# First cross-attention of a four-layer block: values taken as the turned, biased keys; the layer norm's turned copy moved from VectorE to ScalarE; and four pipeline steps in a new order on every engine

## Chip, cores and metric

One Trainium2 chip, one of its cores. The metric is the device time of one execution of the program, in microseconds (us). The kernel is one hand-written program that runs on all engines of the core: TensorE (PE in the rows), VectorE (DVE), ScalarE (ACT), GpSimd (POOL) and the DMA queues of SyncE (SP) and ScalarE.

## What is computed

Four residual layers over 16 tiles of 128 tokens with 256 features. Only the first one is touched:

```
# x, ctx: (16, 128, 256); W: (256, 256); b: (256,)
def _L0_xattn_ref(proj_p, proj_q, W, b):            # proj_p = layernorm(x), proj_q = ctx
    trans_q = jnp.einsum('bqh,oh->bqo', proj_q, W) + b
    att_weights = jnp.einsum('bph,bqh->bpq', proj_p, trans_q)
    att_norm = jax.nn.softmax(att_weights, axis=-1)
    att_vec = jnp.einsum('bpq,bqh->bph', att_norm, proj_q)
    out = jax.nn.relu(jnp.einsum('bph,oh->bpo', att_vec, W) + b)
    return out

x = x + jnp.tanh(g_xattn[0]) * _L0_xattn_ref(_layernorm(x), ctx, W, b)
x = x + jnp.tanh(g_ffn[0])   * product_key_ffn(_layernorm(x), ...)      # layer 2
x = x + jnp.tanh(g_xattn[1]) * linear_attention(_layernorm(x), ctx, ...) # layer 3
x = x + jnp.tanh(g_ffn[1])   * routed_experts(_layernorm(x), ...)        # layer 4
```

A row of the softmax sums to one. So `att_norm @ ctx @ W.T + b` is the same as `att_norm @ (ctx @ W.T + b)`, and `ctx @ W.T + b` is `trans_q`, which the kernel holds turned (features on partitions) as the keys `tqs`.

## The kernel before, in words

Each layer is a software pipeline over the 16 tiles. The function `pipeline` calls one step function per engine: `step_a` is the first attention (stage a), `step_b` layer 2, `step_c` layer 3. Step t of stage a works on up to five tiles at once: a branch `if k in live` handles tile t - k. The first steps are written out, the middle ones are a hardware loop of two steps, and the last ones (the drain) are interleaved with the first steps of stage b: drain step, step 0 of b, drain step, step 1 of b, and so on. Within an engine the order of the code is the order of execution; between engines there are only semaphores. `a["xT"]`, `a["sc"]` and so on count finished tiles; `wait(eng, sem, n)` waits until n tiles are finished.

What happens to one tile in stage a, with the lines of the profile:

- SyncE loads the tile `xs` (L370) and the turned context `ctxb` (L372) into one of two buffers. The context of tile t waits until the second reader of the buffer, the value product `vw`, has finished with tile t - 2.
- VectorE: `bn_stats` (L338), `bn_aggr` (L340), variance plus epsilon `ve` (L342). GpSimd: `rstd` (L351). VectorE: `ln_apply` writes `xn` (L346).
- TensorE turns `xn` into bank 0 (`transpose2`, L1085); VectorE copies that to `xT` (L589).
- TensorE computes the turned keys `tq` = W ctxT in bank 1 (L1137); ScalarE adds the bias and writes `tqs` (L933, two instructions).
- TensorE computes the values `vw` = ctx W.T in bank 2, called table_dots in the rows (L1102); ScalarE copies them to `vws` (L915).
- TensorE: scores (L1123). VectorE: their negated row maximum `nmax` (L582). ScalarE: exponential with row sum (L926). TensorE turns `prob` (L1116), ScalarE copies it (L920), TensorE multiplies with the values into `outA` (L1111).
- VectorE: reciprocal of the row sum (L564), `u` = out * rsum + b (L572), relu and gate (L578), sum into `xs` (L586).

Two more things lie in the first steps. TensorE folds two weights of stage b into `simw` (L1095, at t = 3), which ScalarE copies (L905, L906). ScalarE's queue issues four weight transfers of stage b of 1,024 KB each, one per step from t = 2 to t = 5 (L910).

Stage b begins on VectorE with its own `bn_stats` (L634), goes over GpSimd's `scale_and_shift` (L473), ScalarE's `xn` (L992) and `xT` (L971), and then VectorE and GpSimd carry most of it.

Of the kernel before, what the change touches and what calls it, by code (L numbers as in the profile page):

```python
# [78 lines left out]
def build(nc, x, ctxT, rows, cols, w0, wup, wdn, wq, keys, demb, uemb, wkv, wqc, woc,  # L79
# [13 lines left out]
    with ExitStack() as ctx:  # L93
# [76 lines left out]
        r_buf, at3 = carve(region3, at3, 2, D)  # L170
# [150 lines left out]
        a = sems("a", "ve rstd xn xT xTs tq tqs vw vws sc mx ex ri pt pts o u r x")  # L321
# [45 lines left out]
        def _(sp):  # L367
            def load_a(t, q, live):
                wait(sp, ln_bn, t - 1)
                sp.dma_start(x_at(t), x[tile_of(t)].rearrange("a p d -> (a p) d")).then_inc(ld_x[q], 16)  # L370
                wait(sp, a["vw"], t - 1)
# [9 lines left out]
            def load_c(t, q, live):  # L381
                if 0 in live:
                    if isinstance(t, int):
                        sp.wait_ge(a["vw"], T)
                    wait(sp, c["kv"], t - 1)
                    sp.dma_start(ctxb[:, q], ctxT[tile_of(t)].rearrange("a p k n -> (a p) k n")).then_inc(ld_cc[q], 16)
# [16 lines left out]
        def _(pool):  # L403
# [102 lines left out]
            pipeline(pool, T, 5, step_a, then=(5, step_b, LAG_B, (8, step_c, LAG_C, None)))  # L506
# [36 lines left out]
        def _(dve):  # L543

            def step_a(t, q, live):
# [15 lines left out]
                if 3 in live:  # L561
                    s, r = t - 3, 1 - q
                    dve.wait_ge(a["ex"], s + 1)
                    dve.reciprocal(rsum[:, r:r + 1], esum[:, r:r + 1]).then_inc(a["ri"], 1)  # L564
                if 0 in live:
                    dve.wait_ge(ld_x[q], loads(t, q))
                    ln_stats(dve, x_at(t), q, t, a["ve"])
                if 4 in live:
                    s = t - 4
                    dve.wait_ge(a["o"], s + 1)  # L570
                    held(dve, a["ri"], s + 1)
                    dve.scalar_tensor_tensor(out=u_buf[:, q], in0=outA[q][:, 0:D], scalar=rsum[:, q:q + 1],  # L572
                                             in1=r_b0, op0=ALU.mult, op1=ALU.add).then_inc(a["u"], 1)
                if 0 in live:
                    ln_apply(dve, xn[:, q], x_at(t), q, t, a["rstd"], a["xn"])
                if 4 in live:
                    dve.wait_ge(a["u"], s + 1)
                    dve.tensor_scalar(r_buf[:, q], u_buf[:, q], 0.0, gate[:, 0:1], ALU.max, ALU.mult)\  # L578
                       .then_inc(a["r"], 1)
                if 2 in live:  # L580
# [3 lines left out]
                if 4 in live:  # L584
                    dve.wait_ge(a["r"], s + 1)
                    dve.tensor_tensor(x_at(s), x_at(s), r_buf[:, q], ALU.add).then_inc(a["x"], 1)  # L586
                if 1 in live:
                    dve.wait_ge(a["xT"], t)
                    dve.tensor_copy(xT[:, 1 - q].rearrange("p k n -> p (k n)"), banks[0][:, 0:D]).then_inc(a["xTs"], 1)  # L589
# [185 lines left out]
            pipeline(dve, T, 5, step_a, then=(5, step_b, LAG_B, (8, step_c, LAG_C, None)))  # L775
# [114 lines left out]
        def _(act):  # L890
# [7 lines left out]
            def step_a(t, q, live):  # L898
# [3 lines left out]
                if isinstance(t, int) and t == 3:  # L902
# [4 lines left out]
                if isinstance(t, int) and 2 <= t < 6:  # L907

                    dst, src = ((dembs, demb), (wups, wup), (wdns, wdn), (uembs, uemb))[t - 2]
                    act.dma_start(dst, src).then_inc(ld_b, 16)  # L910
                if 2 in live:
                    s = t - 2
                    act.wait_ge(a["vw"], s + 1)
                    wait(act, a["o"], s - 1)
                    act.activation(vws[:, q], banks[2][:, 0:D], ACT.Copy).then_inc(a["vws"], 1)  # L915
                if 3 in live:
# [498 lines left out]
```

## Time and profile before

| what | value |
|---|---|
| median of 3 runs | 705.43 us (702.73 to 706.0) |
| the profiled execution, its own time | 705.3 us |
| its span, first to last instruction | 703.6 us |
| busy share of the span | PE 90%, DVE 75%, POOL 63%, ACT 45% |
| mean granted clock of TensorE | 0.955 |

Stage a takes about the first 65 us of the span. The shares are means over four stages with different limits, so for this change only the rows of the first 100 us matter.

### The profile page before, as it was taken

How to read it: one execution, taken by the hardware profiler on the slowest of the kernel's cores; microseconds unless marked ns; L12 is line 12 of the kernel's file. 1: busy time of each engine (PE TensorE's matmuls, PEld its weight loads, DVE VectorE, ACT ScalarE, POOL GpSimd, SP SyncE). 2: the span in 40 equal slices, each digit the busy share in tenths (PEclk: the TensorE clock that was granted, in tenths of full speed). 3: DMA queues.
4: the chain of work that ended last, by engine and by line, in shares of the span. 5: the costliest groups of instructions: out<-in, count | busy, mean ns of one | idle time of the engine just before them, and what ended most of it. 6: DMA issues, size and time to landing. Idle time of an engine off the chain costs nothing.

```text
span 703.6 us, 13259 instructions
## 1 busy us (share of the span) xinstructions
PE 631.4 (90%) x3588; PEld 524.7 (75%) x3589; DVE 528.4 (75%) x1387; ACT 319.9 (45%) x686; POOL 446.1 (63%) x460
## 2 busy tenths in 40 slices
PE   5799679999999999999889999995449999999993
PEld 5787446777777777776678888884448999999992
DVE  3587999999999999999836898986734545455441
ACT  2344455666666666665434555553012323323230
POOL 2111677999999999999752676767025565656551
PEclk9999889999999999999999999997559999999998
DMA  6623000000000000000007656540101111211110
GB/s 217 238 84 112 1 0 1 1 1 1 0 0 0 0 0 0 0 0 1 0 1 262 210 161 210 162 148 30 63 15 49 47 62 45 58 44 48 55 37 8
DMA packets 19729, 41.73 MB, mean 59 GB/s; under 512 B 4014, under 2 KB 12207, under 8 KB 19057
## 3 DMA queue, kind: packets, MB, share of 16 engines
q1 hardware_dynamic: 14400, 26.24, 11.5%
q0 software_dynamic: 3312, 8.13, 4.0%
q10 hardware_dynamic: 1984, 6.98, 2.8%
q8 instruction: 14, 0.23, 0.1%
q14 instruction: 19, 0.15, 0.1%
HBM read 37.14 MB, written 5.11 MB: 60 GB/s over the span
## 4 chain that ended last, share of the span: by engine, by line
PE 47%; DVE 26%; issue 16%; DMA 6%; POOL 2%; ACT 1%; DVEq 1%; SPq 0%; POOLq 0%; ACTq 0%
PE bank L1359 9%; DVE kept_dots L600 8%; DVE region L605 5%; PE table_dots L1345 5%; DMA region<-tokens,index_in 4%; PE kept_dots L1345 4%; PE table_dots L1203 3%; PE bank L1085 2%; PE kept_dots L1277 2%; PE bank L1137 2%; PE kept_dots L1279 2%; PE table_dots L1288 2%; PE bank L1257 2%; PE bank L1298 2%; PE bank L1266 2%
## 5 line engine op out<-in xcount | busy, mean ns | idle before, releaser
L436 POOL TENSOR_TENSOR region<-region 128x1024 f32<-128x1024 f32 x64 | 124.6, 1960 | 13.0 <-PE bank L1163 13.0
L351 POOL TENSOR_TENSOR rstd<-ve,neg_half 128x1 f32<-128x1 f32 x55 | 30.5, 554 | 100.4 <-DVE ve L342 100.3
L444 POOL TENSOR_TENSOR region<-region 128x1088 f32<-128x1088 f32 x32 | 82.1, 2567 | 11.4 <-ACT region L943 11.4
L943 ACT ACTIVATE region<-region,rz 128x1088 f32<-128x1088 f32 x64 | 76.5, 1199 | 19.3 <-DVE region L605 12.1
L1359 PE MATMUL bank<-region 128*128 x368 | 83.4, 380 | 0.8 <-DVE region L861 0.8
L600 DVE SCALAR_TENSOR_TENSOR kept_dots<-region,table_dots 128x1024 f32<-128x1024 f32 x64 | 81.6, 1275 | 1.7 <-issue 1.5
L1154 PEld LDWEIGHTS bank<-xT,region 128*128 128x128 f32 x512 | 65.1, 201 | 19.6 <-issue 9.5
L605 DVE TENSOR_TENSOR region<-kept_dots,region 128x1024 f32<-128x1024 f32 x64 | 77.3, 1208 | 0.0
L1154 PE MATMUL bank<-xT,region 128*128 128x128 f32 x512 | 66.1, 285 | 10.6 <-ACT region L949 7.4
L1359 PEld LDWEIGHTS bank<-region 128*128 128x128 f32 x368 | 68.1, 190 | 9.5 <-issue 1.2
L515 POOL DMA_INDIRECT region<-tokens,index_in x23 | 34.8, 1512 | 60.4 <-DVE region L871 38.2
L1071 ACT ACTIVATE region<-table_dots,region 128x128 f32<-128x128 f32 x96 | 27.4, 369 | 84.7 <-PE table_dots L1345 84.7
L1203 PE MATMUL table_dots<-region,xT 128*128 128x512 f32 x128 | 60.7, 618 | 5.1 <-DVE kept_dots L600 3.8
L1146 PE MATMUL bank<-region 128*128 128x256 f32 x256 | 61.9, 385 | 2.1 <-DVE xs L698 2.1
L1170 PE MATMUL bank<-region 128*128 128x256 f32 x256 | 57.9, 379 | 0.0
L1146 PEld LDWEIGHTS bank<-region 128*128 128x128 f32 x256 | 47.2, 194 | 8.0 <-DVE xs L698 2.7
L1170 PEld LDWEIGHTS bank<-region 128*128 128x128 f32 x256 | 47.4, 190 | 5.8
L955 ACT ACTIVATE region<-bank 128x512 f32<-128x512 f32 x32 | 19.1, 596 | 68.8 <-PE bank L1163 68.8
L1071 ACT ACTIVATE region<-kept_dots,region 128x128 f32<-128x128 f32 x88 | 25.2, 369 | 52.3 <-PE kept_dots L1345 52.3
L1203 PEld LDWEIGHTS table_dots<-region,xT 128*128 128x128 f32 x128 | 23.6, 195 | 32.6 <-issue 23.9
L1345 PEld LDWEIGHTS table_dots<-xT,region 128*128 128x128 f32 x384 | 46.0, 197 | 2.4 <-DVE xT L881 1.8
L1345 PE MATMUL table_dots<-xT,region 128*128 128x128 f32 x384 | 46.3, 280 | 1.4 <-DVE xT L881 1.4
(198 smaller groups left out, 1382.1 us busy)
## 6 DMA issues: line engine op xcount, KB each, us to landing
region<-in_w SPq DMA_DIRECT2D x32, 512.0 KB, 4.8
ctxb<-in_ctxT SPq DMA_DIRECT2D x32, 128.0 KB, 2.1
xs<-in_x SPq DMA_DIRECT2D x16, 128.0 KB, 2.1
tokens<-xs SPq DMA_DIRECT2D x16, 128.0 KB, 4.5
region<-in_demb ACTq DMA_DIRECT2D x1, 1024.0 KB, 4.9
region<-in_wup ACTq DMA_DIRECT2D x1, 1024.0 KB, 4.8
region<-in_wdn ACTq DMA_DIRECT2D x1, 1024.0 KB, 5.6
region<-in_uemb ACTq DMA_DIRECT2D x1, 1024.0 KB, 4.9
```

What stands on the lines that cost most here:

```text
L436: pool.tensor_tensor(score[:, r, h, 0:HID].rearrange("p (a b) -> p a b", b=NK), simE[:, r, h, 0:NX].unsqueeze(2).to_broadcast([P, NX, NK]) ...
L444: pool.tensor_tensor(score[:, q, h + 1], score[:, q, h], score[:, q, h + 1], ALU.add)\
L600: dve.scalar_tensor_tensor(out=kept_dots[:, :], in0=score[:, r, h, 0:HID], scalar=top[:, r, h, TOP - 1:TOP], in1=table_dots[:, :], op0=ALU ...
L605: dve.tensor_tensor(score[:, r, h, 0:HID], kept_dots[:, :], score[:, r, h, 0:HID], ALU.mult)\
L943: act.activation(score[:, q, h], score[:, q, h], ACT.Silu, scale=rz[:, q, h:h + 1])\
L1071: last = act.activation(hTd[:, r, m * P:(m + 1) * P], banks[2 + 2 * r + g][:, (m % 4) * P:(m % 4 + 1) * P], ACT.Relu, bias=b1s[:, bass.ds( ...
L1146: last = pe.matmul(y_b, hT[:, r, m * P:(m + 1) * P], wdns[:, m], start=(m == 0), stop=False)
L1154: last = pe.matmul(up_b[:, m * P:(m + 1) * P], wups[:, k, (4 * g + m) * P:(4 * g + m + 1) * P], xT[:, q, k], start=(k == 0), stop=(k == KC ...
L1170: last = pe.matmul(y_b, pickT[:, q, m * P:(m + 1) * P], uembs[:, m], start=False, stop=(m == IC - 1))
L1203: last = pe.matmul(banks[2 + g], xT[:, q, k], dembs[:, k, g * BANK:(g + 1) * BANK], start=(k == 0), stop=(k == KC - 1))
L1345: last = pe.matmul(banks[2 + 2 * r + g][:, m * P:(m + 1) * P], w1_slot[r][:, k, (4 * g + m) * P:(4 * g + m + 1) * P], xT[:, r, k], start=( ...
L1359: last = pe.matmul(banks[6][:, 0:D], hTd[:, q, m * P:(m + 1) * P], w2s[:, bass.ds(e, 1), m].rearrange("p a n -> p (a n)"), start=(m == 0), ...
```

## The change

Values: the product `vw` (two matmuls of 256 columns) goes. TensorE turns the biased keys `tqs` back instead (`vt`, two transposes of 128 columns) and ScalarE copies them as before; the bias then comes with the values, so VectorE's three last operations (`u`, relu and gate, sum) become two. The copy of the turned `xn` moves from VectorE (L589) to ScalarE. The steps are put in a new order on every engine, and the pipeline of stage a has four steps instead of five: `tq` of a tile runs one step earlier, the transpose of `prob` one step earlier, the output one step earlier. The context buffer is free once `tq` has read it. `simw` is made at t = 1 and copied at t = 2, and the four weight transfers are issued two and two at t = 2 and t = 3.

```diff
@@ SyncE
-                wait(sp, a["vw"], t - 1)
+                wait(sp, a["tq"], t - 1)
@@ VectorE, step_a: new order (A0..A3 = tile t .. tile t-3; s = t-3, r = 1-q)
+                if A0:
+                    dve.wait_ge(ld_x[q], loads(t, q))
+                    dve.bn_stats(stats[:, q, :], x_at(t)).then_inc(ln_bn, 1)
+                if A1:
+                    wait(dve, a["xT"], t - 2)
+                    ln_apply(dve, xn[:, r], x_at(t - 1), r, t - 1, a["rstd"], a["xn"])
+                if A3:
                     dve.wait_ge(a["ex"], s + 1)
+                    wait(dve, a["u"], s - 1)
                     dve.reciprocal(rsum[:, r:r + 1], esum[:, r:r + 1]).then_inc(a["ri"], 1)
+                if A0:
+                    wait(dve, a["xn"], t - 1)
+                    held(dve, ln_bn, t + 1)
+                    dve.bn_aggr(mv[:, q, :], stats[:, q, :]).then_inc(ln_ag, 1)
+                if A2:
                     dve.wait_ge(a["sc"], t - 1)
+                    wait(dve, a["ex"], t - 3)
                     dve.tensor_reduce(nmax[:, q:q + 1], scoresA[q][:, 0:P], AX.X, ALU.max, negate=True)
-                    dve.scalar_tensor_tensor(out=u_buf[:, q], in0=outA[q][:, 0:D], scalar=rsum[:, q:q + 1],
-                                             in1=r_b0, op0=ALU.mult, op1=ALU.add).then_inc(a["u"], 1)
-                    dve.tensor_scalar(r_buf[:, q], u_buf[:, q], 0.0, gate[:, 0:1], ALU.max, ALU.mult)
-                    dve.tensor_tensor(x_at(s), x_at(s), r_buf[:, q], ALU.add).then_inc(a["x"], 1)
+                if A3:
+                    dve.wait_ge(a["o"], s + 1)
+                    wait(dve, a["x"], s - 1)
+                    dve.tensor_scalar(u_buf[:, r], outA[r][:, 0:D], 0.0, rsum[:, r:r + 1], ALU.max, ALU.mult)
+                if A0:
+                    dve.tensor_scalar(ve[:, q:q + 1], mv[:, q, 1:2], EPS_LN, None, ALU.add).then_inc(a["ve"], 1)
+                if A3:
+                    dve.scalar_tensor_tensor(out=x_at(s), in0=u_buf[:, r], scalar=gate[:, 0:1], in1=x_at(s),
+                                             op0=ALU.mult, op1=ALU.add).then_inc(a["x"], 1)
-                if 1 in live:
-                    dve.tensor_copy(xT[:, 1 - q].rearrange("p k n -> p (k n)"), banks[0][:, 0:D]).then_inc(a["xTs"], 1)
@@ ScalarE, step_a: order now probT(t-3), tqs(t-1), exp(t-2), xT(t-1), vws(t-2)
-                if isinstance(t, int) and 2 <= t < 6:
-                    act.dma_start(dst, src).then_inc(ld_b, 16)
+                if isinstance(t, int) and 2 <= t < 4:
+                    for dst, src in (((dembs, demb), (wups, wup)), ((wdns, wdn), (uembs, uemb)))[t - 2]:
+                        act.dma_start(dst, src).then_inc(ld_b, 16)
+                if 1 in live:
+                    act.wait_ge(a["xT"], t)
+                    wait(act, a["sc"], t - 2)
+                    act.activation(xT[:, r].rearrange("p k n -> p (k n)"), banks[0][:, 0:D], ACT.Copy).then_inc(a["xTs"], 1)
@@ TensorE, step_a: order now scores(t-2), vt(t-2), out(t-3), xT(t-1), tq(t), prob(t-2)
-                    for k in range(KC):
-                        last = pe.matmul(banks[2][:, 0:D], ctxb[:, q, k], w0s[:, k], start=(k == 0), stop=(k == KC - 1))
-                    last.then_inc(a["vw"], 1)
+                    wait(pe, a["vws"], s)
+                    transpose2(banks[2], tqs[:, q].rearrange("p k n -> p (k n)"), a["vt"])
+                if 0 in live:
+                    pe.wait_ge(ld_ca[q], loads(t, q))
+                    wait(pe, a["tqs"], t)
+...
+                if 2 in live:
+                    pe.wait_ge(a["ex"], s + 1)
+                    wait(pe, a["pts"], s)
+                    pe.transpose(banks[5][:, 0:P], prob[:, q], ident[:, :]).then_inc(a["pt"], 1)
@@ every engine
-            pipeline(eng, T, 5, step_a, ...)
+            pipeline(eng, T, 4, step_a, ...)
```

On TensorE, the first of the two steps in the loop of stage a, before:

```order
L1102 MATMUL table_dots<-region,ctxb 128x256 x2
L1106 REGISTER_ALU
L76 REGISTER_ALU
L1111 MATMUL bank<-region 128x256
L1116 MATMUL kept_dots<-ident,region 128x128
L1119 REGISTER_ALU
L1123 MATMUL table_dots<-region,xT 128x128 x2
L1128 REGISTER_ALU
L1085 MATMUL bank<-ident,xn 128x128 x2
L1133 ISA
L1137 MATMUL bank<-ctxb,region 128x128 x4
```

And now, the same half of the loop:

```order
L1110 MATMUL table_dots<-region,xT 128x128 x2
L76 REGISTER_ALU
L1091 MATMUL table_dots<-ident,region 128x128 x2
L1121 MATMUL bank<-region 128x256
L1123 REGISTER_ALU
L1091 MATMUL bank<-ident,xn 128x128 x2
L1127 ISA
L1131 MATMUL bank<-ctxb,region 128x128 x4
L1137 MATMUL kept_dots<-ident,region 128x128
```

The scores stand first, the two wide matmuls of the values have become two narrow transposes right behind the scores, and the transpose of `prob` (kept_dots<-ident) stands last, behind `tq`.

On VectorE, the second of the two steps in the loop, before:

```order
L564 RECIPROCAL rsum<-esum 128x1
L338 ISA
L338 BN_STATS stats<-xs 128x6
L297 REGISTER_ALU
L340 BN_AGGR mv<-stats 128x2
L342 TENSOR_SCALAR ve<-mv 128x1
L572 SCALAR_TENSOR_TENSOR region<-bank,rsum,rowb 128x256
L346 TENSOR_SCALAR xn<-xs,mv,rstd 128x256
L578 TENSOR_SCALAR region<-region,gate 128x256
L582 TENSOR_REDUCE nmax<-kept_dots 128x1
L586 ISA
L586 TENSOR_TENSOR xs<-xs,region 128x256
```

Behind it stands `L589 COPY xT<-bank 128x256`, the last instruction of the step. The same half now:

```order
L564 ISA
L564 BN_STATS stats<-xs 128x6
L345 TENSOR_SCALAR xn<-xs,mv,rstd 128x256
L571 RECIPROCAL rsum<-esum 128x1
L296 REGISTER_ALU
L575 BN_AGGR mv<-stats 128x2
L579 TENSOR_REDUCE nmax<-kept_dots 128x1
L585 TENSOR_SCALAR region<-bank,rsum 128x256
L589 TENSOR_SCALAR ve<-mv 128x1
L592 ISA
L592 SCALAR_TENSOR_TENSOR xs<-region,gate,xs 128x256
```

Two operations of 256 elements are gone, and `ve`, whose result GpSimd needs, now lies a whole `bn_stats` ahead of the `xn` that uses `rstd`.

On ScalarE, the written-out steps t = 2 and t = 3 now, up to the keys of t = 3:

```order
L905 ACTIVATE gate<-rowb 128x4
L909 ACTIVATE region<-bank 128x512
L910 ACTIVATE region<-bank 128x512
L914 DMA region<-in_demb 128x2048
L914 DMA region<-in_wup 128x2048
L924 ACTIVATE region<-bank,colb 128x128 x2
L931 ACTIVATE region,esum<-table_dots,nmax 128x128
L936 ACTIVATE xT<-bank 128x256
L941 ACTIVATE region<-table_dots 128x256
L914 DMA region<-in_wdn 128x2048
L914 DMA region<-in_uemb 128x2048
```

Before, the copies of `simw` stood in step t = 3, and one transfer each in the steps 2 to 5.

## Rows read from the trace of the kernel before

**Rows 1.** Stretches: us, then busy us (count) per engine, PEclk, DMA share, GB/s.

```profile
20.00:24.00 4.00, 2.74 (x17) 2.00 (x15) 0.65 (x3) 0.16 (x1) 0.00 (x0) 1.00 0.99 387
24.00:28.00 4.00, 1.71 (x7) 1.45 (x8) 3.46 (x13) 1.42 (x6) 1.09 (x2) 0.77 0.42 127
50.00:62.00 12.00, 11.95 (x82) 10.51 (x81) 10.56 (x38) 5.31 (x22) 2.19 (x4) 1.00 0.26 76
80.00:100.00 20.00, 14.28 (x53) 9.06 (x52) 18.20 (x39) 10.98 (x13) 11.14 (x9) 0.83 0.00 0
```

**Rows 2.** The chain that ended last, one step of stage a: start, us, what.

```profile
53.34 0.68 PE kept_dots L1123 x4
54.02 0.22 PE bank L1085 x2
54.24 0.89 PE bank L1137 x8
55.13 0.87 PE table_dots L1102 x4
56.00 0.43 PE bank L1111 x2
56.43 0.11 PE kept_dots L1116
```

**Rows 3.** Timeline, VectorE's step and the TensorE load that waits: start, duration, instruction.

```profile
52.87 0.15 DVE L564 RECIPROCAL rsum<-esum 128x1 f32<-128x1 f32 x1
...
53.31 0.52 PEld L1123 LDWEIGHTS kept_dots<-region,xT 128*128 128x128 f32 x4 [0.34 <-DVE xT L589]
...
53.86 0.48 DVE L572 SCALAR_TENSOR_TENSOR region<-bank,rsum,rowb 128x256 f32<-128x256 f32 x1
...
54.53 0.41 DVE L346 TENSOR_SCALAR xn<-xs,mv,rstd 128x256 f32 x1 [0.18 <-POOL rstd L351]
...
54.85 0.35 DVE L578 TENSOR_SCALAR region<-region,gate 128x256 f32<-128x256 f32 x1
...
55.12 0.28 DVE L582 TENSOR_REDUCE nmax<-kept_dots 128x1 f32<-128x128 f32 x1
...
55.69 0.42 DVE L589 COPY xT<-bank 128x256 f32<-128x256 f32 x1
...
56.02 0.15 DVE L564 RECIPROCAL rsum<-esum 128x1 f32<-128x1 f32 x1
```

**Rows 4.** The chain again: TensorE's first keys, unwaited scores, a copy on ScalarE.

```profile
7.20 0.66 PE bank L1085 x2
7.87 1.72 PE bank L1137 x8
...
31.30 0.45 PE table_dots L1123 x4
...
68.10 0.40 ACT xT L971
```

**Rows 5.** Timeline, TensorE's wait behind the fifth load of `xs`.

```profile
26.20 0.47 PE L1116 MATMUL kept_dots<-ident,region 128*128 128x128 f32 x1 [2.78 <-ACT region L926]
```

**Rows 6.** All loads of `xs`; then issues of 15.9 to 24.1 us: KB, median us.

```profile
DMA to landing us min/median/max: 1.9/2.1/5.7
...
ctxb<-in_ctxT SPq DMA_DIRECT2D x3, 128.0 KB, 4.3
```

**Rows 7.** Timeline, keys of tiles 7 and 15, then stage b's ramp.

```profile
34.77 1.06 PE L1137 MATMUL bank<-ctxb,region 128*128 128x128 f32 x8
...
60.48 1.06 PE L1137 MATMUL bank<-ctxb,region 128*128 128x128 f32 x8
...
64.66 0.42 DVE L634 BATCH_NORM_STATS2 stats<-xs 128x6 f32<-128x256 f32 x1
...
90.58 0.46 DVE L572 SCALAR_TENSOR_TENSOR region<-bank,rsum,rowb 128x256 f32<-128x256 f32 x1
...
91.81 1.22 DVE L605 TENSOR_TENSOR region<-kept_dots,region 128x1024 f32<-128x1024 f32 x1
```

More of the change, by code:

```diff
@@ L560, in step_a @@
                     dve.memset(same_expert[:, :].rearrange("p (e t) -> p e t", e=E)[:, :, 0], 0.0)
-                if 3 in live:
-                    s, r = t - 3, 1 - q
+                A0, A1, A2, A3 = (k in live for k in range(4))
+                s, r = t - 3, 1 - q
+                if A0:
[4 more added lines that the diff above has]
+                    ln_apply(dve, xn[:, r], x_at(t - 1), r, t - 1, a["rstd"], a["xn"])
@@ L928, in step_a @@
                 if 1 in live:
-                    s, r = t - 1, 1 - q
-                    act.wait_ge(a["tq"], s + 1)
-                    wait(act, a["sc"], s - 1)
-                    for k in range(KC):
-                        last = act.activation(tqs[:, r, k], banks[1][:, k * P:(k + 1) * P], ACT.Identity,
-                                              bias=colb[:, k:k + 1])
-                    last.then_inc(a["tqs"], 1)
+                    act.wait_ge(a["xT"], t)
+                    wait(act, a["sc"], t - 2)
+                    act.activation(xT[:, r].rearrange("p k n -> p (k n)"), banks[0][:, 0:D], ACT.Copy)\
+                       .then_inc(a["xTs"], 1)
+                if 2 in live:
+                    act.wait_ge(a["vt"], s + 1)
+                    wait(act, a["o"], s - 1)
+                    act.activation(vws[:, q], banks[2][:, 0:D], ACT.Copy).then_inc(a["vws"], 1)
             def silu(p, q, h):
@@ L1089, in step_a @@
             def step_a(t, q, live):
-                if isinstance(t, int) and t == 3:
+                if isinstance(t, int) and t == 1:
                     pe.wait_ge(ld_keys, 48)
@@ L1097, in step_a @@
                     last.then_inc(simw_mm, 1)
+                s, p, r = t - 2, t - 3, 1 - q
                 if 2 in live:
-                    s = t - 2
-                    wait(pe, a["vws"], s)
-                    for k in range(KC):
-                        last = pe.matmul(banks[2][:, 0:D], ctxb[:, q, k], w0s[:, k], start=(k == 0), stop=(k == KC - 1))
-                    last.then_inc(a["vw"], 1)
-                if 4 in live:
-                    s = t - 4
-                    pe.wait_ge(a["pts"], s + 1)
-                    pe.wait_ge(a["vws"], s + 1)
-                    if isinstance(t, int) and s < 2:
-                        pe.wait_ge(simw_done, 2)
-                    wait(pe, a["u"], s - 1)
-                    pe.matmul(outA[q][:, 0:D], probT[:, q], vws[:, q], start=True, stop=True).then_inc(a["o"], 1)
-                if 3 in live:
-                    s, r = t - 3, 1 - q
-                    pe.wait_ge(a["ex"], s + 1)
-                    wait(pe, a["pts"], s)
-                    pe.transpose(banks[5][:, 0:P], prob[:, r], ident[:, :]).then_inc(a["pt"], 1)
-                if 2 in live:
-                    s = t - 2
                     pe.wait_ge(a["xTs"], s + 1)
```

79 lines of the change are left out of this document (34 added, 45 removed).

## The prediction

> **What bounds the kernel now.** I read the page for the shares, then the stretches, then the chain and the timeline of one step. The shares of the page mislead here: TensorE is busy nearly all of the stretch from 50 to 62 us, at the full granted clock, and VectorE 10.56 of 12 us [rows 1]. One step of stage a takes (60.48 - 34.77) / 8 = 3.21 us, by the start of the key product of tile 7 and of tile 15 [rows 7]. In the chain every piece of a step is TensorE's: 0.68 + 0.22 + 0.89 + 0.87 + 0.43 + 0.11 = 3.20 us [rows 2]. But the 0.68 of the scores is 0.45 where nothing is waited for [rows 4], and the 0.23 more is a wait: the load of `xT` for the scores stands until VectorE's last operation, L589, is done [rows 3]. VectorE's own step, from one reciprocal to the next, is 56.02 - 52.87 = 3.15 us [rows 3]. So there are two nearly equal bounds: TensorE with 2.97 us of work, and VectorE with a row of operations of 3.15 us at whose end TensorE waits. A change must lower both, and this one does.
>
> Before tile 4 something else bounds: from 20 to 24 us the DMA engines are full (share 0.99, 387 GB/s) and VectorE nearly idle [rows 1], after which TensorE stood 2.78 us for the exponential [rows 5].
>
> **The steady step, TensorE.** Removed: the value product, 0.87. Added: two transposes, which cost what L1085's two cost, 0.22 [rows 2]. The step becomes 0.45 + 0.22 + 0.43 + 0.22 + 0.89 + 0.11 = 2.32 us (scores, `vt`, out, `xT`, `tq`, `prob`).
>
> **VectorE.** From the 3.15 go: the copy L589 with 56.02 - 55.69 = 0.33, the gate operation L578 with 55.12 - 54.85 = 0.27, and the wait for `rstd`: from `u` to `xn` it is 54.53 - 53.86 = 0.67 now, where an operation of this size takes 0.33 of issue, so 0.34 less [rows 3]. That wait is gone because a sum, a `bn_stats` and a loop's register work now lie between `ve` and `xn`. What is left is 3.15 - 0.94 = 2.21 us. The two new operations on `u` and `xs` were not in the trace; I take them like the old ones (bounds 0.35 and 0.48 each [rows 3]), which is plus or minus 0.1 per step.
>
> **ScalarE** had 5.31 of 12 us [rows 1], 1.42 per step; with the copy of 0.40 (the same copy, L971, in stage b [rows 4]) it is 1.8. Three engines stay below 2.4, so TensorE is the bound if no loop of waits is longer.
>
> **The waits, walked through one step** (0 is where TensorE starts the scores; a result lands 0.16 after the chain's piece, as 1.06 to 0.89 for `tq` [rows 2, 7]). Scores land at 0.61; maximum 0.28, exponential and its sum some 0.56, two handovers of 0.05: about 1.6, and `prob` is turned only at 2.21. Its copy (at most 0.40) is ready at 2.9, wanted by out at 2.4 + 0.67 = 3.07. Out lands at 1.26; then on VectorE `u` 0.48, the sum 0.43, `bn_stats` 0.42, `xn` 0.41 and some 0.2 between: 3.2, wanted by the turn of `xn` at 2.4 + 1.10 = 3.5. The smallest slack is 0.2 to 0.3 us, so a step of 2.32 grows by small gaps only. I take 2.45; bounds 2.32 and, if slacks of this size turn into waits twice a step, 2.8.
>
> **The start.** TensorE begins with `tq` of tile 0, once the weights are there, at 7.2, where the first turn stood [rows 4]; at the slow pace of that moment it takes 1.72 [rows 4], until 8.9. Then `simw`, 16 records at the same 0.215 each, 3.4 us, until 12.3; the turn of tile 0 and `tq` of tile 1 until 13.5. ScalarE issues the first two weight transfers after its copies of `simw`, at about 13.5, the other two near 16. They are 4.2 MB, and with some 0.7 MB of loads beside them 4.9 MB, at 387 GB/s 12.7 us, and a good 1 us for the first bytes: the queues are full until 27.5. In that time a context load lands in 4.3 us; over the whole stage the median of the loads of `xs`, which are as large, is 2.1 [rows 6]. The context of tile t leaves when `tq` of t - 2 has ended: 0.4 to issue, 4.3 to land, 0.9 for `tq`, so 5.6 us for two tiles. From 13.5 that gives the ends of `tq` of tiles 3, 5 and 7: 19.1, 24.7, 30.3. Its start for tile 7 is then 29.4; I take 30.0, since `simw` and the table load of ScalarE leave no room to begin earlier. Before it was 34.77 [rows 7]: **4.8 us won**. Bounds: with the longest load of the trace, 5.7 [rows 6], until 27.5, it starts at 32; with no starved load, 13.5 + 6 x 2.45 - 0.9 = 27.3. So 2.8 to 7.5.
>
> On how the weight transfers treat the loads: the loads that shared the queues with two of them took 4.3 at the median [rows 6]; four could make it worse. The Trainium skill (DMA: Bandwidth & Descriptors, Queues, rings and completion order) says that each DMA engine goes round between the queue rows that have work, a packet at a time; by it the depth of ScalarE's row would not matter and the number above stands, without it the third rival below does.
>
> **Steady part.** Tiles 7 to 15 are 8 steps: 8 x (3.21 - 2.45) = **6.1 us** (bounds 7.1 and 3.3).
>
> **Handover.** Stage b's first `bn_stats` came 64.66 - 60.48 = 4.18 after `tq` of tile 15 began [rows 7]. Now: 0.89 + 0.11 to the end of step 15, then out lands at 1.26, `u` and sum with 1.0: 3.3. **0.9 us.**
>
> **Ramp of stage b.** The drain has one step less. In the fourth interleaved step VectorE spends 91.81 - 90.58 = 1.23 us on `u`, gate and sum of the last tile [rows 7], while it is busy 18.2 of 20 us [rows 1]. That is gone: **1.2 us** (0, if another engine holds the ramp there).
>
> The sum is 4.8 + 6.1 + 0.9 + 1.2 = 13.0 us. From the profiled execution's own 705.3 us (1.7 above its span; the median is 705.43, so both are the same) that gives 692.3, which I give as 692.5. All of it lies on the chain: the chain goes from stage a straight into stage b, and the loads of stages b and c (the four transfers are over at 27.5, wanted after 50) hide behind stage a.
>
> **Rivals.** First, **a loop of waits holds the step.** For: slacks of 0.2 to 0.3 us in three loops, and before, too, the step was 0.24 above TensorE's own work. Against: before, VectorE had no slack at all, now it has 0.2. A step of 2.8 gives 692.3 + 2.8 = 695; one of 3.2, VectorE and TensorE taking turns, 698.4.
>
> Second, **bunched transfers starve the loads.** Four in the queue instead of one or two; if a load waits 8 us for its turn, two tiles take 9.3, `tq` of tile 7 starts at 35 and the start wins nothing: 692.3 + 4.8 = 697.1.
>
> Third, **slower: TensorE's clock falls.** The new order leaves TensorE short gaps in every step and longer ones until 27.5. After the wait of 2.78 us the granted clock was 0.77, and with TensorE busy 14.28 of 20 us it was 0.83 [rows 1, 5], so part of the time at 1.2 instead of 2.4 GHz. At 1.2 GHz a step is 2 x 2.32 = 4.64: eight of them cost 8 x (4.64 - 3.21) = 11.4 more than before, and against the other 6.9 won that is 709.8. It decides from an average step of 3.21 + 6.9 / 8 = 4.07, that is with three quarters of the steps at the low clock. Against it: 2.32 of 2.45 us busy, and 20 to 24 us, busy 2.74 of 4, still had 1.00 [rows 1]. The Trainium skill (TensorE: Matmul & The Clock Gate, A second HAM failure mode: psum-queue depth-cycling) describes this: short idles between groups of matmuls, as a kernel goes round its PSUM banks, let the clock swing. This case's rows at 50 to 62 us go round the banks in the same way and show 1.00.
>
> Fourth, **it is given back.** Stage b could meet its own limit so early that a prompter stage a only makes it wait, e.g. in GpSimd's products; about 703. Against: no row between the two stages shows an engine waiting for anything but the chain.
>
> **Chances.** As forecast, 689 to 696: 0.70. Loop of waits: 0.13, bunched transfers 0.09, given back 0.05, clock 0.03. The bounds of the terms together give 705.3 - (7.5 + 7.1 + 0.9 + 1.2) = 688.6 and 705.3 - (2.8 + 3.3 + 0.5) = 698.7; that takes in most of the first two rivals, so the range is 688.5 to 699. A measurement of this kernel tells about 0.5%, 3.5 us, from no change: faster 0.92 (the first three cases), same 0.05, slower 0.03.
>
> **What would show it.** In the profile after: the start of successive `tq` 2.4 to 2.5 us apart from about 30 us on; no wait of TensorE's scores for `xT`; no wait of `xn` for `rstd`; `tq` of tile 7 near 30 and of tile 15 near 49.6; stage b's first `bn_stats` near 53; the stretch after it the same, less 1.2 us. The prediction is wrong if the scores' load waits for ScalarE's copy of `xT` (ScalarE has five operations in a fixed order, and this one stands behind the exponential), if the granted clock falls below 0.9 between 15 and 50 us, or if the context loads land in 6 us and more.

## The result, and the profile after

| | before | changed |
|---|---|---|
| median | 705.58 us (17 runs) | 700.6 us (17 runs) |
| ratio, 95% interval | 1 | 0.9939 [0.9925, 0.9953] |
| profiled execution, span | 703.6 us | 698.1 us |

The change is 0.6% faster, some 4.3 us by the ratio; forecast were 13 us and 692.5, so the time lies outside the range of 688.5 to 699. Every execution compared below was a fast one but for one of the ten of the run e6_wide, which took 3,336 us without a known cause and is left out of its ratio.

First the steady step. The chain of the changed kernel, one step of stage a (start, us, what), answers to [rows 2]:

```profile
51.69 0.11 PE kept_dots L1137
51.80 0.45 PE kept_dots L1110 x4
52.25 0.22 PE table_dots L1091 x2
52.47 0.43 PE bank L1121 x2
52.90 0.22 PE bank L1091 x2
53.12 0.89 PE bank L1131 x8
```

It is the forecast step, piece for piece: 2.32 us, and no piece holds a wait. The hardware loop holds two steps; the other one is the same but for its scores, which take 0.68 or 0.70 here, since the load of their weights begins some 0.23 us late, for which the trace names no engine ("issue"). That makes 2.43 on the average. The stretch of 36 to 50 us has TensorE busy all of it at the full granted clock, VectorE 11.97 and ScalarE 10.74 of 14:

```profile
36.00:50.00 14.00, 14.00 (x112) 12.82 (x112) 11.97 (x45) 10.74 (x42) 3.29 (x6) 1.00 0.37 107
```

Then the start. In the timeline TensorE comes to the keys of tile 3 and waits for their context. The stretches beside it have the queues full, and the granted clock is 0.79 and 0.78 from 20 us on (they answer to [rows 1]). The last line is the landing time of all context loads of stage a (compare 5.1 us at most before):

```profile
16.86 0.38 PE L1091 MATMUL bank<-ident,xn 128*128 128x128 f32 x2
21.35 1.19 PE L1131 MATMUL bank<-ctxb,region 128*128 128x128 f32 x8 [4.10 <-DMA ctxb<-in_ctxT]
...
26.18 1.16 PE L1131 MATMUL bank<-ctxb,region 128*128 128x128 f32 x8 [0.38 <-DMA ctxb<-in_ctxT]
```

```profile
16.00:20.00 4.00, 1.25 (x10) 0.90 (x8) 1.30 (x4) 1.85 (x7) 0.79 (x1) 1.00 1.02 425
20.00:24.00 4.00, 2.65 (x16) 2.65 (x17) 0.00 (x0) 0.79 (x3) 0.00 (x0) 0.79 1.03 426
24.00:28.00 4.00, 3.39 (x21) 2.27 (x20) 3.17 (x13) 1.52 (x7) 0.55 (x1) 0.78 0.60 220
```

```profile
DMA to landing us min/median/max: 2.0/2.1/10.3
```

The context of tile 3 left at 13.46 and was used at 21.35: 7.9 us. That of tile 4 left at 15.85 and took 10.3 us, and TensorE began its keys as it landed, at 26.18. From there on the steps have their steady length, so these two loads set the start.

The issues around them show what they stood behind (first the start of each issue, then KB and us from issue to landing; ACTq is ScalarE's queue, SPq SyncE's, L371 the context):

```profile
12.99 0.45 ACTq L914 DMA_DIRECT2D region<-in_wup  x1
13.46 0.33 SPq L371 DMA_DIRECT2D ctxb<-in_ctxT  x1
...
14.77 0.52 ACTq L914 DMA_DIRECT2D region<-in_uemb  x1
...
15.85 0.33 SPq L371 DMA_DIRECT2D ctxb<-in_ctxT  x1
```

```profile
region<-in_wup ACTq DMA_DIRECT2D x1, 1024.0 KB, 7.2
...
region<-in_uemb ACTq DMA_DIRECT2D x1, 1024.0 KB, 11.1
```

The last transfer issued ahead of the context of tile 3 landed at 12.99 + 7.2 = 20.2, the one ahead of tile 4's at 14.77 + 11.1 = 25.9. Each of the two loads came 0.2 to 1.2 us behind the last transfer that had been issued before it, although it stood in another queue.

Then the seam between stage a and stage b, in the timeline (L998 is stage b's `xn`, L919 the copy of the turned `prob`, L1121 the output, L1212 stage b's similarity product):

```profile
56.33 0.42 DVE L638 BATCH_NORM_STATS2 stats<-xs 128x6 f32<-128x256 f32 x1
...
58.51 0.60 ACT L998 ACTIVATE xn<-xs,shift,rstd 128x256 f32<-128x256 f32 x1 [2.37 <-POOL shift L476]
59.01 0.26 ACT L919 ACTIVATE region<-kept_dots 128x128 f32<-128x128 f32 x1
...
59.32 0.70 PE L1121 MATMUL bank<-region 128*128 128x256 f32 x2 [2.48 <-ACT region L919]
...
61.19 3.78 PE L1212 MATMUL bank<-region,xT 128*128 128x512 f32 x4 [0.53 <-ACT xT L977]
...
68.52 1.22 PE L1121 MATMUL bank<-region 128*128 128x256 f32 x2 [3.55 <-ACT region L919]
```

ScalarE's queue holds the copy of `prob` of tile 14 behind stage b's first `xn`, which waits for GpSimd. TensorE needs that copy for its next output and stands 2.48 us; so again 3.55 us for tile 15. The similarity product behind the first of these waits takes 3.78 us, where before it took 1.98:

```profile
68.54 1.98 PE L1214 MATMUL bank<-region,xT 128*128 128x512 f32 x4 [0.56 <-ACT xT L971]
```

The granted clock of the changed kernel was 0.50 there, the lower of its two levels:

```profile
60.00:70.00 10.00, 5.91 (x13) 2.73 (x12) 3.89 (x15) 1.77 (x4) 3.29 (x5) 0.50 0.00 1
```

**One mistake of mine in the labels.** The keys at 34.77 and 60.48 in [rows 7] are those of tiles 6 and 14, not 7 and 15. Counted right, tile 7 stood at 37.91 and tile 15 at 63.65. The step of 3.21 us is not touched by it, and the sum hardly: the start term was then a forecast of 7.9 instead of 4.8, and the handover one of 1.0 to 3.3, a loss of 2.3, instead of a gain of 0.9. Computing the keys one step earlier brings them away from stage b's first operation by one step. With the labels right the ledger is this, as leads over the kernel before (us):

| term | forecast | measured | from |
|---|---|---|---|
| start, to the keys of tile 7 | 7.9 | 4.4 | 37.91 - 33.48 |
| steady, 8 steps | 6.1 | 6.3 | step 2.43 instead of 3.22 |
| handover to stage b | -2.3 | -2.4 | 8.33 lead at 56.33 |
| stage b's first steps | +1.2 | -1.5 | 6.85 lead from the fifth tile on |
| layer 3 | 0 | 0.0 | 6.81 at its last reciprocal |
| layer 4 | 0 | -1.3 | 5.5 at the end |
| sum | 12.9 | 5.5 | |

"Measured" is the difference of the two profiled executions. 7.4 us are missing: 3.5 at the start, 2.7 at the seam, 1.3 in the last layer.

### The profile page after: what moved, and what is told of

It is laid out like the page before. It is cut to its first block, busy times and chain, and to the rows that moved or that the text cites. A ratio compares the mean times of both kernels' runs of the same rounds, so it can differ in the third digit from the quotient of the medians.

```text
span 698.1 us, 13267 instructions
## 1 busy us (share of the span) xinstructions
PE 624.3 (89%) x3556; PEld 518.9 (74%) x3557; DVE 514.1 (74%) x1355; ACT 323.8 (46%) x702; POOL 445.9 (64%) x460
## 4 chain that ended last, share of the span: by engine, by line
PE 46%; DVE 27%; issue 16%; DMA 7%; POOL 2%; DVEq 1%; ACT 1%; SPq 0%; POOLq 0%; ACTq 0%
PE bank L1357 9%; DVE kept_dots L604 8%; DVE region L609 6%; PE table_dots L1343 5%; DMA region<-tokens,index_in 4%; PE kept_dots L1343 4%; PE table_dots L1201 3%; PE bank L1091 2%; PE kept_dots L1275 2%; DMA ctxb<-in_ctxT 2%; PE bank L1131 2%; PE kept_dots L1277 2%; PE table_dots L1286 2%; PE bank L1255 2%; PE bank L1296 2%
## 5 line engine op out<-in xcount | busy, mean ns | idle before, releaser
L1077 ACT ACTIVATE region<-table_dots,region 128x128 f32<-128x128 f32 x96 | 27.4, 368 | 86.5 <-PE table_dots L1343 86.5
L1201 PE MATMUL table_dots<-region,xT 128*128 128x512 f32 x128 | 59.2, 605 | 3.8 <-DVE kept_dots L604 2.6
L1343 PEld LDWEIGHTS table_dots<-xT,region 128*128 128x128 f32 x384 | 47.5, 202 | 2.4 <-DVE xT L885 1.8
L1343 PE MATMUL table_dots<-xT,region 128*128 128x128 f32 x384 | 47.7, 285 | 1.4 <-DVE xT L885 1.4
L1201 PEld LDWEIGHTS table_dots<-region,xT 128*128 128x128 f32 x128 | 23.2, 191 | 30.5 <-issue 23.0
## 6 DMA issues: line engine op xcount, KB each, us to landing
region<-in_uemb ACTq DMA_DIRECT2D x1, 1024.0 KB, 11.1
```

What stands on the lines that cost most here:

```text
L1077: last = act.activation(hTd[:, r, m * P:(m + 1) * P], banks[2 + 2 * r + g][:, (m % 4) * P:(m % 4 + 1) * P], ACT.Relu, bias=b1s[:, bass.ds( ...
L1201: last = pe.matmul(banks[2 + g], xT[:, q, k], dembs[:, k, g * BANK:(g + 1) * BANK], start=(k == 0), stop=(k == KC - 1))
L1343: last = pe.matmul(banks[2 + 2 * r + g][:, m * P:(m + 1) * P], w1_slot[r][:, k, (4 * g + m) * P:(4 * g + m + 1) * P], xT[:, r, k], start=( ...
```

## The experiments

Times of the profiles, in us: start of the keys of tiles 7 and 15, stage b's first statistics, the last reciprocal of layer 3. The ratio is to the kernel before, measured beside it, so compare ratios and not medians. "Changed" is the kernel of the change; after_again is the same kernel once more.

| run | median | ratio, 95% | keys 7 | keys 15 | stage b | layer 3 |
|---|---|---|---|---|---|---|
| before | 705.58 | 1 | 37.9 | 63.7 | 64.7 | 478.9 |
| changed | 700.6 | 0.9939 [0.9925, 0.9953] | 33.5 | 53.0 | 56.3 | 472.1 |
| after_again | 701.26 | 0.9933 [0.9907, 0.9958] | 32.9 | 52.5 | 55.9 | 473.0 |
| e1_spread | 701.27 | 0.9946 [0.9926, 0.9965] | 30.5 | 50.0 | 53.4 | 470.2 |
| e11_spread_again | 701.55 | 0.9949 [0.9934, 0.9965] | 33.6 | 53.1 | 56.5 | 472.7 |
| e2_late | 698.45 | 0.9904 [0.9883, 0.9926] | 27.4 | 50.1 | 53.5 | 470.6 |
| e10_behind_only | 694.77 | 0.9857 [0.9838, 0.9875] | 26.3 | 46.0 | 51.0 | 466.7 |
| e3_actlag | 696.2 | 0.9875 [0.9847, 0.9903] | 35.4 | 54.9 | 58.2 | 469.0 |
| e4_late_actlag | 693.28 | 0.9841 [0.9814, 0.9869] | 28.1 | 49.8 | 53.2 | 465.5 |
| e8_behind_loads | 692.67 | 0.9807 [0.9778, 0.9836] | 26.0 | 45.7 | 50.6 | 466.1 |
| e9_early | 694.71 | 0.9853 [0.9827, 0.988] | 31.2 | 50.9 | 54.3 | 466.4 |
| e5_xt_dve | 707.61 | 1.0023 [1.0003, 1.0043] | 33.8 | 58.5 | 62.9 | 480.1 |
| e6_wide | 707.39 | 1.0022 [0.9998, 1.0045] | 38.4 | 63.9 | 68.2 | 481.2 |
| e7_before_bunched | 706.97 | 1.0012 [0.9991, 1.0034] | 37.5 | 63.1 | 64.1 | 480.3 |

**The start: spread transfers.**

```diff
-                if isinstance(t, int) and 2 <= t < 4:
+                if isinstance(t, int) and t in (2, 3, 4, 5):
-                    for dst, src in (((dembs, demb), (wups, wup)), ((wdns, wdn), (uembs, uemb)))[t - 2]:
-                        act.dma_start(dst, src).then_inc(ld_b, 16)
+                    dst, src = ((dembs, demb), (wups, wup), (wdns, wdn), (uembs, uemb))[(2, 3, 4, 5).index(t)]
+                    act.dma_start(dst, src).then_inc(ld_b, 16)
...
-            pipeline(act, T, 4, step_a, then=(5, step_b, LAG_B, (8, step_c, LAG_C, None)))
+            pipeline(act, T, 4, step_a, 6, then=(5, step_b, LAG_B, (8, step_c, LAG_C, None)))
```

The 6 makes ScalarE write out six steps, so that t is a number in all four.

> The changed kernel with its four weight transfers issued one per step at t = 2, 3, 4, 5 as before the change (ScalarE writes out six steps). Theory 1 (the bunched transfers starve the loads at the start): the context load of tile 3, which took 7.9 us from issue to TensorE's use, lands in about 5; the key product of tile 7 starts near 31.5 instead of 33.5, and the kernel is 2 us faster than the changed one, near 698.5. Rival (the sheer bytes bound the start, however they are issued): tile 7 starts at 33.5 again and the time is that of the changed kernel, 700.6.

> The run e1_spread once more: in the profile it was 3.0 us ahead of the changed kernel at tile 7 and 1.9 to 2.9 at the end of layer 3, in the timed runs it was not ahead. If the profile is right: 698 to 699. If the timed runs are right: 700 to 701.5, and spreading over the steps 2 to 5 is worth less than a timed run can tell.

The first profile was 3 us ahead at tile 7, the second not at all (33.6). The timed runs of both say 0.995, as the changed kernel. The longest context load was 6.1 and 7.0 us instead of 10.3, and yet it is not worth anything that a timed run tells: more loads now stand behind a transfer, each for a shorter time. A single profile does not decide here, since three with the same start (changed, after_again, e3_actlag) have tile 7 between 32.9 and 35.4. Bunching as such is not the cause: theory 1 in this form fell.

**Later transfers**, steps 5, 7, 9, 11 (the same edit with other numbers):

> The changed kernel with the four weight transfers issued one every second step, at t = 5, 7, 9 and 11, so that none lies in the queues before tile 5. Theory 1: no load waits longer than about 4 us, the step is 2.4 to 2.5 us from tile 2 on, the key product of tile 7 starts at 13.5 + 6 x 2.45 - 0.9 = 27.3, and the kernel is some 6 us faster than the changed one: 694.5. Rival (something else in the first steps, the latency of the loads behind SyncE's own queue, or the clock): tile 7 starts at 31 or later and less than 2.5 us are won.

Until tile 7 it went as predicted at first: 27.4, where 27.3 was written. But then the step that each transfer met took 2.8 to 4.3 us instead of 2.43, and at tile 15 it is 2.8 us ahead of the changed kernel instead of 6. In time it is 0.35% faster, some 2.5 us where 6 were expected. So each transfer of 1,024 KB beside the loads costs about a microsecond, wherever between tiles 5 and 12 it lies.

**Transfers behind the last load of stage a:**

```diff
@@ ScalarE, step_a
-                if isinstance(t, int) and 2 <= t < 4:
...
+                if isinstance(t, int) and t == T:
+                    act.wait_ge(ld_x[1], 8 * T)
+                    act.wait_ge(ld_ca[1], 8 * T)
+                    for n, (dst, src) in enumerate(((wups, wup), (dembs, demb), (wdns, wdn), (uembs, uemb))):
+                        act.dma_start(dst, src).then_inc(ld_b if n < 2 else ld_b2, 16)
@@ TensorE, step_b
                 if isinstance(t, int) and t == 1:
-                    pe.wait_ge(ld_b, 64)
...
+                if isinstance(t, int) and t == 3:
+                    pe.wait_ge(ld_b2, 32)
                 if isinstance(t, int) and t == 2:
+                    pe.wait_ge(ld_b, 32)
```

TensorE's wait for the weights is split and moved to where it first uses each pair.

> The changed kernel with the weight transfers issued behind the loads of tile 15, and ScalarE's order at the seam as in the changed kernel. Theory 1 (the start term failed by the transfers alone): the start and the steady steps run as predicted, tile 7 near 27 and tile 15 near 46.5, 6 us or more ahead of the changed kernel at stage b's first statistics, and TensorE waits 2 us and more in the seam again. In time 3 to 6 us faster than the changed one, since the last runs showed that stage b's first steps can give back up to 4 us at the low clock: 695 to 697.5. Rival (all is given back): 699 or more.

In the stretches of this kernel TensorE is hardly ever short of work from 24 to 48 us (23.75 of 24) and the queues are a third full; the transfers then fill them from 48 to 60:

```profile
24.00:48.00 24.00, 23.75 (x188) 21.68 (x186) 20.27 (x78) 17.14 (x67) 5.48 (x10) 1.00 0.32 90
48.00:56.00 8.00, 3.59 (x17) 2.42 (x18) 3.16 (x11) 3.56 (x13) 0.89 (x3) 0.92 0.98 400
56.00:60.00 4.00, 3.45 (x4) 0.84 (x3) 0.91 (x3) 0.00 (x0) 0.00 (x0) 0.50 1.01 420
```

Keys of tile 7 at 26.3 and of tile 15 at 46.0: 7 us ahead of the changed kernel, 5.3 at stage b's statistics, and 694.8 us, with an interval that lies clear of the changed kernel's. The four transfers beside the loads were the whole loss of the start, and more than the 3.5 us that were missing there, since my forecast had allowed for part of it. The new place has a price of its own: the issues stand ahead of ScalarE's copy of the turned `prob` in its queue and hold it for 1.85 us, for which TensorE waits 1.34, so from the keys of tile 15 to stage b's first statistics it takes 5.0 us instead of 3.4.

**The old kernel with bunched transfers** (the new issue code, at t = 2 and 3, put into the kernel before):

> The kernel before with only the issue of the four weight transfers changed to two and two at t = 2 and t = 3. Theory 1 (bunching starves the loads): a context load takes 8 us or more instead of 5.1 at most, TensorE's first steps end later, but the last transfer is over by about 30 us too, so 1 to 3 us slower than before. Rival (bytes alone count, or the old start hides it): within 0.7 us of before.

A context load then takes up to 7.2 us, and the time is that of before, 1.0012: the rival. Here too the slow loads landed with the transfers issued ahead of them (16.19 + 7.2 = 23.4 behind 15.72 + 7.6 = 23.3). Why it costs nothing is argued and not shown: with a step of 3.2 us the loads have more slack, and the start of that kernel waits in any case.

**The seam.** ScalarE's steps of stage b begin one drain step later; nothing else:

```diff
-            pipeline(act, T, 4, step_a, then=(5, step_b, LAG_B, (8, step_c, LAG_C, None)))
+            pipeline(act, T, 4, step_a, then=(5, step_b, 1, (8, step_c, LAG_C, None)))
```

> The changed kernel with only ScalarE's order at the seam of the two stages changed: ScalarE's steps of stage b begin one drain step later, so that the copies of the turned prob of tiles 14 and 15 stand ahead of stage b's first two xn. Theory 2 (in the seam TensorE waits for ScalarE's copy of prob behind stage b's xn, 2.48 us and 3.55 us, and drops to the low clock): the out product of tile 14 starts near 56.7 instead of 59.3, that of tile 15 right behind stage b's first similarity product, the similarity product of stage b takes 2.0 instead of 3.8 us, and the kernel is 2.5 to 3.5 us faster than the changed one: 697.5. Rival (the seam is set by VectorE and GpSimd, scale_and_shift ahead of xn): less than 0.8 us faster, 700.

In the timeline of this kernel (L998 and L919 as above), the copy of `prob` of tile 14 stands ahead of `xn`, the output follows at once, and the similarity product takes 2.81 us:

```profile
57.93 0.28 ACT L919 ACTIVATE region<-kept_dots 128x128 f32<-128x128 f32 x1
...
58.59 0.60 PE L1121 MATMUL bank<-region 128*128 128x256 f32 x2
...
61.10 0.60 ACT L998 ACTIVATE xn<-xs,shift,rstd 128x256 f32<-128x256 f32 x1 [0.83 <-POOL shift L476]
...
61.84 0.41 PE L1091 MATMUL bank<-ident,xn 128*128 128x128 f32 x2 [1.46 <-ACT xn L998]
...
62.78 2.81 PE L1212 MATMUL bank<-region,xT 128*128 128x512 f32 x4 [0.53 <-ACT xT L977]
65.39 1.06 PE L1121 MATMUL bank<-region 128*128 128x256 f32 x2
```

The output of tile 15 is right behind it: no wait of 3.55 us. It starts 65.39 - 58.24 = 7.2 us after stage b's first statistics; in the changed kernel it was 68.52 - 56.33 = 12.2. Ahead of the product TensorE still waits, 0.86 us for `prob` and 1.46 for `xn`. From stage b's first statistics to the last reciprocal of layer 3 it takes 410.8 us; the changed kernel takes 415.7, the kernel before 414.2. The ratio 0.9875 is 0.6% below that of the changed kernel, some 4 us, more than the 2.5 to 3.5 expected. Theory 2 stands for the waits. For the clock it does not: the product took 2.81 us, not 2.0, and in the three runs below with the same order at the seam it took 3.78 again.

**Both together**, the transfers at t = 5, 7, 9, 11 and the order at the seam:

> Both edits of the two runs before: late weight transfers, and ScalarE's stage b one drain step later. Theories 1 and 2 together: 6 and 3 us add up, near 691.5, a version faster than both kernels and about the predicted time. Rival: the gains overlap, or the clock takes one back: 694 or more.

Measured side by side, the edit at the seam takes 698.45 to 693.28, 5.2 us. Both edits give 11.2 us over the kernel before, near the predicted time; the expectation, 691.5, was 1.8 lower, because the late transfers did not give their 6.

**The order at the seam, with the transfers behind the last load (e8) and at the very start (e9):**

> The changed kernel with ScalarE's order at the seam as in the run e3_actlag, and with all four weight transfers issued only when the loads of tile 15 have landed (first drain step of ScalarE, the two that stage b needs first ahead; TensorE waits for them at its first use instead of before stage b). Theory 1 (each weight transfer beside the context loads costs the loads' time, wherever in stage a it lies: 4.4 us in all when spread, 6.6 us when bunched): no context load takes over 2.5 us after tile 3, the step is 2.43 us from tile 2 on, the key product of tile 7 starts at 27.3 and that of tile 15 at 46.8, 3.0 us earlier than with the transfers at t = 5 to 11, and the kernel takes about 690.5. Rival (the step is disturbed by something else, or the late transfers stall stage b): 693 or more.

> The same order at the seam, and all four weight transfers issued at ScalarE's first step, at 7 us, while TensorE folds simw. Theory 1: they fill the queues until about 18.5; the context loads of tiles 2 and 3 take 8 us and more, TensorE waits some 2 to 3 us for them while it is at its start anyway, and from tile 4 on the step is 2.43: tile 15 near 49.5, about 692.5. Rival (bunching is bad wherever it lies): tile 15 at 52 or later, 695.5 or more.

The first is the fastest kernel of the study: ratio 0.9807, 13.6 us faster than before. Its median, 692.67, lies between the 690.5 expected and the rival's 693. Its stage a is as expected (26.0, 45.7; no context load of stage a over 2.6 us after the first two). It is 4.1 us ahead of e4_late_actlag at tile 15 and behind it by 0.6 at the end of layer 3. Some 1.5 us of that went where ScalarE issues the transfers, as in e10_behind_only, the rest, 3.1 us, behind stage b's first statistics. The granted clock from 80 to 100 us was 0.70, against 0.81 in e4_late_actlag; that this is the cause is not shown:

```profile
80.00:100.00 20.00, 16.61 (x55) 11.07 (x54) 16.47 (x37) 9.03 (x10) 16.38 (x11) 0.70 0.01 2
```

In the timed runs it is faster by 0.3% than e4_late_actlag, with intervals that overlap. For e9_early the keys of tile 15 came at 50.9 where 49.5 was expected and 52 would have been the rival's; in the profile that is 4 us ahead of e3_actlag, which has them at t = 2 and 3. In time it is 694.71 where 692.5 was expected, 2.0 us behind e8_behind_loads beside it; its interval overlaps that of e3_actlag widely and that of e8_behind_loads just.

**What bounds the steady step.** The copy of the turned `xn` back on VectorE, last in its step:

```diff
@@ ScalarE, step_a
-                if 1 in live:
-                    act.wait_ge(a["xT"], t)
-                    wait(act, a["sc"], t - 2)
-                    act.activation(xT[:, r].rearrange("p k n -> p (k n)"), banks[0][:, 0:D], ACT.Copy)\
-                       .then_inc(a["xTs"], 1)
@@ VectorE, step_a, behind the sum into xs
+                if A1:
+                    dve.wait_ge(a["xT"], t)
+                    wait(dve, a["sc"], t - 2)
+                    dve.tensor_copy(xT[:, r].rearrange("p k n -> p (k n)"), banks[0][:, 0:D]).then_inc(a["xTs"], 1)
```

> The changed kernel with the copy of the turned xn back on VectorE, as the last operation of its step. Theory (VectorE's row of operations with TensorE's scores waiting at its end was half of the old bound): the steady step grows from 2.43 to about 2.7 us, TensorE's scores wait for VectorE's copy again, and the kernel is some 3 us slower than the changed one. Rival (TensorE alone bounds the step, the copy's place is free): the step stays at 2.45.

The step grows to (58.50 - 33.77) / 8 = 3.09 us, by 0.66 where 0.27 was expected, and the kernel is some 6 us slower than the changed one measured beside it, where 3 was expected: the whole gain of the change is gone. The chain shows why: it is a loop over both engines, copy, scores, turned keys, output, `u`, sum, copy:

```profile
47.30 0.43 DVE xT L597
47.73 0.12 issue
47.85 0.71 PE table_dots L1109 x4
48.56 0.22 PE table_dots L1090 x2
48.78 0.45 PE bank L1120 x2
...
49.40 0.48 DVE region L585
...
50.43 0.43 DVE xT L597
```

From 36 to 55 us VectorE is busy 15.01 and TensorE 15.95 of 19 us, so neither is full. My sum of VectorE's work, 2.21 + 0.33 = 2.54 us, did not see the loop.

Two needless matmuls of 256 columns ahead of the turn of the keys:

```diff
                     wait(pe, a["vws"], s)
+                    for k in range(KC):
+                        pe.matmul(banks[2][:, 0:D], tqs[:, q, k], w0s[:, k], start=(k == 0), stop=(k == KC - 1))
                     transpose2(banks[2], tqs[:, q].rearrange("p k n -> p (k n)"), a["vt"])
```

> The changed kernel with two more matmuls of 256 columns per tile, 0.87 us of TensorE, ahead of the turn of the keys; their result is overwritten, so the output is unchanged. Theory (TensorE bounds the new step): the steady step grows by all of it, from 2.43 to 3.2 to 3.3 us, and the kernel is 9 to 11 us slower than the changed one, slower than before the change. Rival (the step was bound by VectorE, whose old row took 3.15 us, and the value product was nearly free): the step grows by less than 0.4 us.

The step is 3.19 = 2.32 + 0.87, exactly TensorE's sum. TensorE does bound the new step, and the value product was worth 0.76 us of it. The time missed its forecast: 1.0022 of before, some 6 us over the changed kernel where 9 to 11 were expected. In the profile it is 11 us behind at the keys of tile 15 and 9.2 at the end of layer 3, so a loss in stage a, too, reaches the end only in part.

**The last layer.** The changed kernel once more:

> The changed kernel itself once more, for its profile. Theory 3 (one gather of the last layer, 4.76 instead of 3.63 us, took 1.3 us of the profiled execution by chance): the lead over the kernel before at the last reciprocal of layer 3 is 6.8 us again (472.1), and what follows takes 224.7 us as before the change, not 226.0. Rival (the change costs the last layer something): 226 again. The late context loads of tiles 3 and 4 (7.9 and 10.3 us) and TensorE's 2.5 us wait in the seam are there again, since they come from the order of the program.

From the last reciprocal of layer 3 to the end it took 226.0 us again. In the chain of the kernel before, the second gather of tokens (DMA, `region<-tokens,index_in`) took 3.63 us; in the changed kernel it took 4.76 and in its repetition 4.86.

So for this kernel it was not a chance of one execution: theory 3 fell. But it is not shown either that the change is the cause. The second gather took 3.61 to 3.69 us in three profiles, the kernel before, e7_before_bunched and e6_wide, and the last of these has the new order; in the other eleven it took 4.37 to 4.86. From the last reciprocal of layer 3 to the end it takes 224.9 to 227.0 us in the twelve profiles with the new order and 224.7 and 224.9 in the two with the old one, so the ranges touch. No run here tells what lengthens the gather; that is open.

## Why the prediction was wrong, point by point

- **What bounds.** Right: two nearly equal bounds. e5_xt_dve shows that the second was more than VectorE's row of operations: the row closed a loop with TensorE, and moving its last link to ScalarE is worth 0.66 us a step.
- **The steady step.** Right to 0.02 us: 2.45 forecast, 2.43 measured; no loop of waits held it (first rival: no). TensorE waits for no engine there. That the 0.13 I put on top of 2.32 fits so well is partly luck: it is not made of small waits but of 0.23 to 0.26 us in every second step that no engine causes.
- **The start.** The step that failed: "a context load lands in 4.3 us" while the queues are full. That was the median of three loads issued behind one or two transfers (4.3, 5.1) or at their end (2.0). With two and four ahead of them, the two loads that count took 7.8 and 10.3 us, and the term was worth 4.4 instead of 7.9. The queues were full no longer than I had said, until 25.9 against 27.5. My own sign for it, loads of 6 us and more, was there. The second rival had the place and nearly the price (8 us), but not the cause as I put it: spread out over four steps the same bytes cost as much in the timed runs (e1, e11); stage a loses nothing only when no load of it is beside them (e10). The Trainium skill (DMA: Bandwidth & Descriptors, Queues, rings and completion order) says that each DMA engine goes round between the queue rows that have work; that the depth of ScalarE's row would then not matter was my inference. The longest context load was 5.1 us before, 7.2 when the same kernel was bunched, and 10.3 to 10.5 in the changed one and its repetition: in this case the depth does matter, and the measurement decides. The loads came behind the transfers issued before them, as if both queues were one; not quite always, for in e9_early a load issued at 9.17 behind all four landed at 16.3, 4.7 us ahead of the last.
- **The handover.** Its two numbers were those of tile 14 taken for tile 15; with the right one it is a loss of 2.3 us, measured 2.4. It and the start term carried the same slip with opposite signs.
- **The ramp.** The second step that failed: "all of it lies on the chain: the chain goes from stage a straight into stage b". The term was +1.2 us and measured was -1.5. I read only what was removed there, not the order in ScalarE's queue, where the copies of `prob` of tiles 14 and 15 stand behind stage b's `xn`. They did so before, too, but the output that wanted the copy of tile 14 (at 70.36) came behind the similarity product, and TensorE waited only 1.0 us there, for `xn`. The four-step pipeline wants it one step earlier. It cost waits of 2.48 and 3.55 us, and the product between them took 3.78 us instead of 1.98. e3_actlag takes 5.0 us less from stage b's first statistics to the output of tile 15, but the low clock came back in the later runs with its order. Whether the drain's missing step was worth its 1.2 us is not shown: between the third and fourth statistics of stage b, where the operations are gone, the lead stayed at 5.6; it rose by 1.3 in the next step, and in the repetition it rose by 0.8 and fell by 0.4.
- **TensorE's clock.** The third rival did not come in stage a's steps: granted 1.00 from 28 to 52 us. It did come after TensorE had stood still: 0.79 and 0.78 from 20 to 28 us, behind the wait of 4.10, and 0.50 from 60 to 70 us in the seam. At the start it hid behind the context of tile 4, which TensorE had to wait for all the same. The sign I had given, below 0.9 between 15 and 50 us, came true without costing time of its own, as far as the trace shows. The rival was priced for the wrong place.
- **Given back.** The fourth rival, 0.05, was partly so: 1.5 us at the seam and 1.3 in the last layer. The first was to be seen in the order of ScalarE's rows; the second I could not have read.
- **The whole.** With both failed steps mended (e8_behind_loads) the time is 692.67, the number of the forecast. That is in part luck: the start then wins 4 us more than forecast (tile 7 at 26.0 instead of 30.0), and the handover, stage b and the last layer lose about as much.

## What to carry to other kernels

When a step gets shorter, recompute the slack of its loads with all that shares the queues, and move bulk transfers behind the last load rather than spreading them. Put them, too, behind what the issuing engine still has to do for the others. A pipeline with one step less changes its seams: read, on every engine, what stands ahead of the last tile's operations once the next stage's first steps are interleaved. Sum each engine's work, but also follow the loops over two engines: an operation of 0.33 us moved off VectorE was worth 0.66 us a step.

## What the runs showed of the hardware

- A load of 128 KB on SyncE's queue took 2.0 to 2.2 us with idle queues and 7.8 and 10.3 us behind two and four transfers of 1,024 KB on ScalarE's queue (changed kernel). Both landed 0.2 to 1.2 us after the last transfer issued ahead of them.
- Two profiles of one and the same program (e1_spread, e11_spread_again) differ by 3.1 us at tile 7, with the queues shared between loads and transfers (share 0.99 and 1.03, 397 and 401 GB/s from 16 to 24 us in the second); in e8_behind_loads and e10_behind_only, which have no sharing and the same order up to there, tile 7 came at 26.0 and 26.3.
- A lead at the end of stage a is no measure of the time: in e8_behind_loads a lead of 2.5 us over e4_late_actlag at stage b's first statistics was a loss of 0.6 at the end of layer 3, with a granted clock of 0.70 against 0.81 from 80 to 100 us.
- A gather of the last layer took either 3.61 to 3.69 us (three profiles) or 4.37 to 4.86 (eleven). Not explained.
